# Wide-step scores in row-half pairs with one exponential per two banks, and a later shuffle of the inverse sums

### What is the reference?

```python
def reference(x, ...):
    xn = layernorm(x)
    # attention: 16 heads of width 16, no mask
    q = rotary_pair(xn @ Wq_down.T + bq_down, Wq_up, bq_up)
    k = rotary_pair(xn @ Wkv_down.T + bkv_down, Wk_up, bk_up)
    v = (xn @ Wkv_down.T + bkv_down) @ Wv_up.T + bv_up
    attn = softmax(einsum('bhqd,bhkd->bhqk', q, k) / sqrt(16))
    a = einsum('bhqk,bhkd->bhqd', attn, v).reshape(1, 1024, 256) @ Wo.T + bo
    # experts: each token goes to one of 8, scaled by sigmoid(its logit)
    routed = down_e(up * silu(gate)) with gate, up = split(scaled_x @ gate_up_e)
    shared = silu(xn @ sgate) * (xn @ sup) @ sdown
    return x + a + shared + routed
```

### What does the change do?

In steps from 51 on the heads are made in the order 0, 2, 1, 3, so that two successive score tiles read different row halves, into the neighbouring banks 2 and 3 and then 0 and 1. One ScalarE instruction takes the exponential of both banks (128x1024), writing heads `pair` and `pair + 2`. A bank is refilled only when the exponential of its pair is done. The weighing of two steps before moves between the two pairs (for the first key tile of a unit, behind both). VectorE's shuffle of the last inverse sums moves from before `routed(2)` to behind it, and `routed(2)` is taken out of the loop. GpSimd's program is the same.

```diff
--- before.py
+++ after.py
@@ -77,9 +77,13 @@
 SCORE_BANKS, WIDE_BANKS = (0, 1, 7), (2, 3, 0, 1)
 
 
+WIDE_ORDER = (0, 2, 1, 3)
+
+
 def score_no(m, kt, j):
 
-    return GH * (NT * m + kt) + j
+    step = NT * m + kt
+    return GH * step + (j if step < WIDE else WIDE_ORDER.index(j))
 
 
 FIRST_WIDE = score_no(WIDE // NT, WIDE % NT, 0)
@@ -92,7 +96,9 @@
 def ring_before(e):
 
     earlier = [f for f in range(max(e - 8, 0), e) if ring_bank(f) == ring_bank(e)]
-    return earlier[-1] + 1 if earlier else 0
+    if not earlier:
+        return 0
+    return earlier[-1] + 1 if earlier[-1] < FIRST_WIDE else earlier[-1] // 2 * 2 + 2
 
 
 def build_kernel(nc, x, lat_w, lat_b, up_w, up_b, v_w, v_b, rope_c, rope_s, router_w, sgu_w, sdn_w,
@@ -516,6 +522,13 @@
                     act.wait_ge(hid_ready, 8)
                 if step >= 3:
                     act.wait_ge(probs_used, step - 2)
+                if step >= WIDE:
+                    for pair in range(2):
+                        e = GH * step + 2 * pair
+                        act.wait_ge(ring_full, e + 2)
+                        nc.scalar.activation(probs_of[step % 3][:, pair::2, :], ps[:, ring_bank(e):ring_bank(e) + 2, :], ACT.Exp,
+                                             scale=HD ** -0.5).then_inc(ring_read, 2)
+                    return
                 for j in range(GH):
                     e = score_no(m, kt, j)
                     act.wait_ge(ring_full, e + 1)
@@ -719,10 +732,11 @@
                     dve.wait_ge(den_ready, 4)
                     dve.wait_ge(attn_ready, 3)
                 nc.vector.reciprocal(den[:, 3, tt], den[:, 3, tt]).then_inc(inverted, 1)
-                if part == 1:
-                    dve.wait_ge(inverted, 5)
-                    nc.vector.memset(wait_slot[:, :], 0.0)
-                    nc.vector.stream_shuffle(rden[:, :], den[:, 3, :], [(i + HD) % STRIP for i in range(STRIP)]).then_inc(rden_ready, 1)
+
+            def shuffle_inverted():
+                dve.wait_ge(inverted, 5)
+                nc.vector.memset(wait_slot[:, :], 0.0)
+                nc.vector.stream_shuffle(rden[:, :], den[:, 3, :], [(i + HD) % STRIP for i in range(STRIP)]).then_inc(rden_ready, 1)
 
             def maxima(m, c, tiles):
                 for i in tiles:
@@ -815,8 +829,10 @@
             routed(1)
             token_sum(1)
             invert_part(1)
-
-            with dve.Fori(2, TILES - 1) as i:
+            routed(2)
+            shuffle_inverted()
+
+            with dve.Fori(3, TILES - 1) as i:
                 routed(i)
             gate_up_product(TILES - 1)
 
@@ -1233,21 +1249,28 @@
                     step = NT * m + kt
                     n = AHEAD + 2 * step
                     was_m, was_kt = (step - 2) // NT, (step - 2) % NT
+                    if step >= WIDE:
+                        score_tile(g, c, kt, 0)
+                        score_tile(g, c, kt, 2)
+                        if was_kt > 0:
+                            weigh(was_m, was_kt, ALL)
+                        score_tile(g, c, kt, 1)
+                        score_tile(g, c, kt, 3)
+                        if was_kt == 0:
+                            if was_m < 2 * NG - 1:
+                                pe.wait_ge(acc_read, was_m)
+                            weigh(was_m, 0, ALL)
+                        continue
                     score_tile(g, c, kt, 0)
-                    if step < WIDE:
-                        max_part(n, 0)
+                    max_part(n, 0)
                     score_tile(g, c, kt, 1)
-                    if step < WIDE:
-                        max_part(n, 1)
+                    max_part(n, 1)
                     if step < 2:
                         sgu_product(28 + 2 * step)
-                    elif step >= WIDE and was_kt > 0:
-                        weigh(was_m, was_kt, ALL)
                     elif was_kt > 0:
                         weigh(was_m, was_kt, LEFT, False)
                     score_tile(g, c, kt, 2)
-                    if step < WIDE:
-                        max_part(n + 1, 0)
+                    max_part(n + 1, 0)
                     if step >= 2 and was_kt == 0:
                         if was_m == 0:
                             pe.wait_ge(gu_read, 2 * NT)
@@ -1255,11 +1278,10 @@
                             pe.wait_ge(acc_read, was_m)
                         weigh(was_m, 0, ALL)
                     score_tile(g, c, kt, 3)
-                    if step < WIDE:
-                        max_part(n + 1, 1)
+                    max_part(n + 1, 1)
                     if step < 2:
                         sgu_product(29 + 2 * step)
-                    elif step < WIDE and was_kt > 0:
+                    elif was_kt > 0:
                         weigh(was_m, was_kt, RIGHT)
 
 
```

### What does the profiler show before the change?

How to read it: one execution, slowest core, us unless ns; L and a number is a source line. 1 busy time by engine, 2 the same in 40 slices (tenths; PEclk the granted TensorE clock), 3 DMA queues, 4 the chain that set the end, 5 groups by cost and what they waited for, 6 DMA issues and landing times.

```text
span 343.1 us, 6129 instructions
## 1 busy us (share of the span) xinstructions
PE 327.9 (96%) x2016; PEld 179.1 (52%) x2017; DVE 253.6 (74%) x311; ACT 219.0 (64%) x385; POOL 147.9 (43%) x144
## 2 busy tenths in 40 slices
PE   6899997998999999999999999999989999999994
PEld 2464564443333333433333333334878888888883
DVE  6457489688899999999999997193785756657123
ACT  1384213145888888888888889996665675666200
POOL 6208974143976030060603004143788844534062
PEclk9999999699999999999999999999999999999999
DMA  7843908349082196400013000744111111111044
GB/s 215 272 129 120 183 1 262 91 126 184 3 231 79 45 418 276 188 2 2 2 34 153 3 1 3 304 173 127 41 46 48 46 46 61 46 46 47 15 111 150
DMA packets 19590, 37.14 MB, mean 108 GB/s; under 512 B 4420, under 2 KB 11972, under 8 KB 18404
## 3 DMA queue, kind: packets, MB, share of 16 engines
q1 hardware_dynamic: 15312, 30.03, 27.6%
q0 software_dynamic: 1264, 4.06, 3.9%
q10 hardware_dynamic: 2992, 2.75, 2.6%
HBM read 26.39 MB, written 10.22 MB: 107 GB/s over the span
## 4 chain that ended last, share of the span: by engine, by line
PE 77%; DVE 9%; issue 6%; POOL 3%; DMA 2%; ACT 1%; POOLq 0%; ACTq 0%; DVEq 0%
PE ps L1214 21%; PE ps L1222 20%; PE ps L1058 7%; PE ps L1121 5%; PE ps L1324 5%; DVE negmax L646 4%; PE ps L1309 3%; PE ps L1306 3%; PE ps L1311 3%; POOL work L1020 2%; PE ps L1318 2%; DMA work<-sorted_y,dest_i 1%; PE ps L1100 1%; PE ps L1276 1%; PE ps L1045 1%
## 5 line engine op out<-in xcount | busy, mean ns | idle before, releaser
L646 DVE TENSOR_REDUCE negmax<-ps 128x1 f32<-128x1024 f32 x128 | 152.9, 1220 | 20.7 <-PE ps L1121 20.2
L522 ACT ACTIVATE probs<-ps 128x512 f32<-128x512 f32 x172 | 92.0, 601 | 13.6 <-PE ps L1214 10.1
L1121 PE MATMUL ps<-stacks 48*128 48x512 f32 x256 | 86.5, 452 | 4.1 <-DVE negmax L646 4.1
L1214 PE MATMUL ps<-stacks 50*128 50x512 f32 x256 | 88.7, 448 | 0.1
L1214 PEld LDWEIGHTS ps<-stacks 50*128 50x128 f32 x256 | 38.1, 184 | 58.9 <-ACT probs L522 35.2
L1222 PE MATMUL ps<-probs,v_ones 128*32 128x256 f32 (+1 forms) x568 | 51.8, 436 | 0.0
L522 ACT ACTIVATE resid<-ps 128x512 f32<-128x512 f32 x84 | 45.6, 603 | 7.7 <-PE ps L1214 6.6
L995 POOL TENSOR_TENSOR staged<-arena,staged 128x1024 fp32r<-128x1024 f32 x15 | 35.6, 2373 | 31.2 <-ACT staged L550 31.2
L1121 PEld LDWEIGHTS ps<-stacks 48*128 48x128 f32 x256 | 35.6, 188 | 16.4 <-DVE negmax L646 12.9
L550 ACT CAST staged<-arena 128x1024 fp32r x30 | 31.2, 1044 | 12.5 <-PE ps L1311 12.4
L1058 PE MATMUL ps<-work 128*128 128x512 f32 x64 | 35.1, 668 | 0.9 <-ACT probs L511 0.9
(11 more groups left out here) (146 smaller groups left out, 399.8 us busy)
## 6 DMA issues: line engine op xcount, KB each, us to landing
arena<-gate_up SPq DMA_DIRECT2D x8, 1024.0 KB, 6.7
arena<-down SPq DMA_DIRECT2D x8, 512.0 KB, 7.9
parts_k<-parts SPq DMA_DIRECT2D x8, 256.0 KB
parts_q<-parts SPq DMA_DIRECT2D x8, 256.0 KB
sorted_x<-den POOLq DMA_DIRECT2D x1, 1920.0 KB, 8.4
tile_x<-sorted_x SPq DMA_DIRECT2D x15, 128.0 KB, 2.0
sorted_y<-probs ACTq DMA_DIRECT2D x15, 128.0 KB, 1.7
stacks<-parts_k SPq DMA_DIRECT2D x6, 256.0 KB, 4.3
```

The lines of the kernel that those rows point to most:

```text
L522: nc.scalar.activation(probs_of[step % 3][:, j, :], ps[:, ring_bank(e), :], ACT.Exp, scale=HD ** -0.5).then_inc(ring_read, 1)
L646: nc.vector.tensor_reduce(negmax[:, c, side, 4 * jj + qt:4 * jj + qt + 1], ps[:, 2 + 2 * (i % 2):4 + 2 * (i % 2), :], AX.XY, ALU.max, nega ...
L1121: last = pe.matmul(ps[:, 2 + 2 * (n % 2) + kh, :], q_stack[rows, g, c, jj, qt * P:(qt + 1) * P], k_stack[rows, g, jj, kh * HALF:(kh + 1) * ...
L1214: pe.matmul(ps[:, ring_bank(e), :], k_stack[rows, g, j % SLOTS, kt * P:(kt + 1) * P], q_stack[rows, g, c, j % SLOTS, :], start=True, stop= ...
```

### How long did it take before?

| what | value |
|---|---|
| median of three runs | 343.86 us |
| the profiled execution, its own time | 344.85 us |
| its span in the profile | 343.1 us |
| TensorE matmul busy | 327.9 us (96%) |
| VectorE busy | 253.6 us (74%) |
| ScalarE busy | 219.0 us (64%) |
| GpSimd busy | 147.9 us (43%) |
| exponentials, both lines of L522 | 256, together 137.6 us, some 0.60 us each |
| weighing of a step in the stage without maxima, in the chain of waits | 8 matmuls, 0.99 to 1.00 us |
| a pair of score and maximum tiles in different row halves, in the chain | 0.23 to 0.42 us |

### What was predicted before the run?

The prediction took ScalarE to set the pace in the steps without maxima and GpSimd's delayed low part to hold up TensorE in expert tile 4: 343.86 - 1.1 + 1.8 = 344.6 us, range 342.3 to 346.0.

### Did it help?

Run time went up by 0.73%.

The changed kernel took 347.46 us, median of 7 runs (346.03 to 347.93), beside 344.19 us for 7 runs of the kernel before (343.60 to 346.52). The ratio is 1.0073 with a 95% interval of 1.0041 to 1.0104: slower, by 2.5 us by this ratio and by 3.3 us by the medians, whose quotient is 1.0095.

A forecast was written before the change was run, and what follows sets the result against it.

The forecast's parts named there:

- its two terms: Over the whole kernel: a gain of 1.1 us in the steps without maxima and a loss of 1.8 us in tile 4.
- Slower by over 0.5%: Whole kernel: the outcome of a time more than 0.5% slower than before, given a chance of 0.17.
- This mechanism: Expert tile 4: late shuffle delays GpSimd's multiplication and, in order, the low part to near 265.1 us, so matmuls wait.
- The step of the loss: Expert tile 4: matmuls that began at 263.29 us wait for the low part, 1.8 us more, and the loss stays.
- The step of the gain: Steps without maxima: ScalarE sets the pace, 1.90 us a step against 2.07 gives 2.0 us; about half, 1.1 us, counted.
- this chain: Steps without maxima: weighing between pairs makes a second pair full after some 3.0 us, where ScalarE wants it after 2.85.
- Row halves: Steps without maxima: overlapping row halves make the pairs possible, but TensorE alone gains nothing while ScalarE leads.
- The lead of tile 3: Expert tile 3: VectorE's four operations of tile 2 come 0.8 us earlier; this lead is spent in tile 4's wait.

### Why was the prediction wrong?

**The direction of the sum was right, one of its two terms was absent and the other too small.** I forecast 344.6 us, 0.7 us above the kernel before, from a gain of 1.1 us in the steps without maxima and a loss of 1.8 us in expert tile 4. Measured were 347.46 us, beside 344.19 for the kernel before, a ratio of 1.0073. The gain was absent and the loss was 3 us in the profile, and the time fell out of the range of 342.3 to 346.0 us. "Slower by over 0.5%", which came, had a chance of 0.17.

**The main cause is the later shuffle.** With it alone the kernel took 348.11 us (ratio 1.0101), with the paired scores alone 344.38 us (ratio 0.9978), beside 344.84 for the kernel before. The shuffle leaves VectorE 2.8 us later (258.50 instead of 255.71 us). GpSimd goes through its program in order, as its rows show: it stands idle for 1.89 us ahead of the product that needs the shuffle, and product, two biases and the low part for tile 4 follow one another, so this low part ends at 264.59 instead of 262.93 us. TensorE waits 2.30 us for it, where it hadn't waited before. With the product moved three tiles later in GpSimd's order and the shuffle left late, that wait was gone and the kernel took 343.70 us, ratio 0.9960 (0.9929 to 0.9990). This mechanism I had foreseen, with 265.1 us for the end of the low part. That the end came so near is partly luck: from the start of the product I counted 6.1 us and 5.95 passed, but the two biases took 1.42 us and not 2.42, and the low part 3.32 and not 2.38. In the kernel before the two biases ran partly beside VectorE's low part of tile 3; now GpSimd's low part for tile 4 had VectorE's of the same tile beside it from its start (261.17 to 262.40 us). No run isolates this.

**The step of the loss that failed: its second half was missing.** I priced only the wait and put the clock behind it at nothing. It cost 1.35 us (264.64 against 263.29 us for the first matmuls on that low part), less than my 1.8, mainly since VectorE's four operations of tile 2 went 1.1 us earlier and not 0.8. But after its 2.30 us of standing still TensorE was granted about half its clock, the level of 1.2 GHz: 0.53 of full speed from 266 to 268 us and 0.61 from 268 to 270 us. From the wait's end to tile 5 it needed 6.37 us (264.64 to 271.01) where it had needed 4.64 (263.29 to 267.93). That is 1.73 us more, for the same matmuls. With ten filler matmuls put into the wait, the clock stayed at 1.00 and the stretch from tile 0 to tile 5 took 29.72 instead of 31.30 us, with the wait's 1.4 us the only loss left against 28.33 before. The whole time of that kernel, 347.53 us, doesn't confirm a gain, as it was late by 1.4 us before the first tile; the clock's share is shown in the trace of the stretch alone.

The Trainium skill, "TensorE: Matmul & The Clock Gate", section "HAM oscillation — how this bites in real kernels", describes matmuls that start cold after a wait for data because the array was throttled in it. The trace agrees that slow matmuls follow a wait: 0.85 us a pair behind the wait of 2.30 us, 0.46 once it was filled. It differs in when: the matmuls that ended the wait weren't slow yet, three pairs still went 0.57, 0.46 and 0.47 us apart, and the slow ones began at 266.14 us, 1.5 us later. The 1.2 us wait of the kernel before, in tile 2, was followed by full speed.

**The step of the gain that failed: ScalarE didn't set the pace.** I took the exponentials as what sets the pace in the steps without maxima, expected 1.90 us a step for the wide ones against 2.07 before, and took half of the gain away for the tie to TensorE. The stage kept its length, 27.67 against 27.73 us. The chain of waits of the kernel before runs through TensorE's scores and weighings there, end to end, with one exponential of 0.61 us in 25 us:

```profile
214.41 0.99 PE ps L1222 x8
215.40 1.11 PE ps L1214 x4
216.51 0.99 PE ps L1222 x8
217.50 0.98 PE ps L1214 x4
```

ScalarE had room. The four exponentials of step 52 took 1.91 us, from 210.79 us to the next row of its timeline, and the mean of the stage was 2.07, so what I read as "hardly a gap" hid some 0.16 us a step:

```profile
212.70 4.25 ACT L522 ACTIVATE probs<-ps 128x512 f32<-128x512 f32 x8
```

The wide exponentials can go faster than I assumed, 1.83 us a step, as the kernel of the pairs alone showed when half of the weighing was left out. With the whole weighing TensorE's own work doesn't allow that: it waited 2.1 us for banks in the 24.99 us of the changed stage, so its work is about 22.9 us, 1.91 a step. Against 24.87 us before, this estimate leaves 2.0 us to win at most. The wait for banks took all of it. It comes from a loop of both engines. The chain of waits of the changed kernel has it, two steps long (start us, us, what):

```profile
212.11 0.50 PE ps L1230 x2
212.61 0.99 PE ps L1238 x8
213.60 0.48 PE ps L1230 x2
...
214.16 0.40 ACT probs L529
214.57 0.52 issue
215.08 1.03 ACT probs L529
216.11 0.04 issue
216.16 0.50 PE ps L1230 x2
```

A pair of banks comes free only when its exponential is done (1.03 us), then come two scores (0.50), the weighing of an earlier step (0.99) and the second pair of scores (0.48), and only then can ScalarE begin the next exponential, behind which the following one is issued 0.92 us later. The loop has 4.05 us for two steps, 2.02 a step, and the steps with other waits bring the mean to 2.08 (24.99 us for 12). I had seen this chain and given it 3.0 us from the first pair's exponential to the second pair one step on; it measured 3.12 (211.04 to 214.16), where ScalarE alone would have needed 2.76 (3 x 0.92). ScalarE's listed waits for scores between 210 and 236 us rose from 0.3 us to 2.1 (line: total, times, longest):

```profile
ACT probs L529 <- PE ps L1230: 1.6, 6, 0.4
ACT resid L529 <- PE ps L1230: 0.5, 2, 0.3
```

With half of the weighing between the pairs left out (0.57 us instead of about 1.0) the loop let go: 3.66 us for two steps, and a stage 1.9 us shorter. That edit shortens TensorE's own work as well; that the loop held the stage is read from the waits of both engines for each other. So the expected gain turned into new waits. How far a shorter weighing would have helped the single exponentials stays open: the one run of it was held back by a granted clock of 0.50 in most of the stage.

**Row halves.** That two scores in different halves run at the same time was right: a pair takes 0.50 us from start to end, like one score alone (0.50). The Trainium skill, "TensorE: Matmul & The Clock Gate", section "Part 3: Packing small matmuls — row/col tiling", says that matmuls in distinct row groups run concurrently; the trace agrees with those 0.50 us for two. TensorE's own work fell by it from 2.07 to 1.91 us a step, but it then waited for the bank of the other pair (0.26 us in two steps of the chain above, 2.1 us in the stage), and nothing was left.

**The lead of tile 3.** I gave it 0.8 us. Its start came 1.12 us earlier, as TensorE's wait of 1.19 us for VectorE's product of tile 2 was gone, and that lead was spent in tile 4's wait, as forecast. Without the wait it stays: with the product on GpSimd moved, tiles 0 to 5 took 27.16 us, 1.17 less than before.

### What carries over to other kernels?

Where an operation is moved later on one engine, follow its consumer's engine in order of program: what stands behind the consumer there is delayed too, and here that, not the moved value, was needed at once. Look as well at what the delayed operations will then run beside: here GpSimd's low part took 3.32 us instead of 2.38. Price a new wait of TensorE with the clock behind it, not only with its length. A timeline that merges instructions can hide small gaps, so take the pace-setter from the chain of waits. Before banks are joined into a larger hand-over, add up the loop of both engines once round, with the work that lies between the two hand-overs, and compare it with the pace of the engine that is to gain.

### What did the hardware show beyond expectation?

A wait of 2.30 us in a stretch where TensorE had been busy throughout was followed by the lower clock level, with matmuls at 0.85 us a pair instead of 0.46, until the full clock was back at 270 us. The level fell some 1.5 us after the wait had ended (1.00 until 266 us, 0.53 from there). The kernel with the late shuffle alone shows it too (0.50 from 266 to 268 us), and with the wait filled the clock stayed at 1.00. A wait of 1.2 us in the kernel before left no trace of it.

The length of a wait alone doesn't settle it. In the kernel before, a wait of 2.2 us for VectorE near 58 us was followed by 0.53 of the clock from 60 to 64 us, but one of 2.1 us from 7 us on by full speed (1.00 from 4 to 14 us). And with half of the weighing left out of the kernel before, the level fell at 214 us (0.63 from 212 to 220 us) with TensorE busy in all of those 8 us. What decides between these cases, no run here shows.
